# Layer 2's edge pass: target products issued one per step from two banks, comparisons made four groups ahead

### Which function is being tuned?

```python
h_prime = (x @ W + b).reshape(n, K, F_OUT)          # K = 8 heads, F_OUT = 32
h_src = jnp.sum(h_prime * a_src, axis=2)
h_trg = jnp.sum(h_prime * a_trg, axis=2)
e = h_src[src] + h_trg[trg]
e = jax.nn.leaky_relu(e, negative_slope=NEG_SLOPE)
e = e - jnp.max(e)
exp_e = jnp.exp(e)
denom = jax.ops.segment_sum(exp_e, trg, num_segments=n)
alpha = exp_e / (denom[trg] + 1e-10)
msg = h_prime[src] * alpha[:, :, None]
out = jax.ops.segment_sum(msg, trg, num_segments=n)
```

### What does the change do?

On TensorE each step's sum is now followed by one target product, that of the step three groups on, with a semaphore increment for each product; two banks (one of them taken from the six banks of the sums, which become five) take the products of even and odd groups, and the wait for the bank to be read is that of two groups before. The tile numbers of the next group are read into registers in the step with k == 4 of each group. The spreading of the maximum goes from step 5 to step 6 of a group. On VectorE the comparison is made four groups ahead and not three, at step 5 and not 6; the reading of the maximum goes from step 5 to 6 and the loading of the tile numbers from 6 to 4. Before the loop TensorE makes the products of three groups, VectorE four comparisons.

```diff
--- before.py
+++ after.py
@@ -3522,7 +3522,7 @@
 
 class Attend:
 
-    SLOTS, BANKS = 40, 6
+    SLOTS, BANKS = 40, 5
     LOW = -1e30
 
     def __init__(self, core, table, target, heads, total, outer):
@@ -3544,7 +3544,7 @@
         self.grown, self.same_set, self.scaled, self.summed, self.added, self.chain_sem = (
             ph.sem(n) for n in ("grown", "same_set", "scaled", "summed", "added", "chain"))
         self.banks = [ph.ps(f"bank{k}") for k in range(self.BANKS)]
-        self.near_bank, self.best_bank = ph.ps("near_bank"), ph.ps("best_bank")
+        self.near_banks, self.best_bank = [ph.ps(f"near_bank{k}") for k in range(2)], ph.ps("best_bank")
 
     def slots(self, g):
         first = g * GROUP % self.SLOTS
@@ -3566,19 +3566,27 @@
             mine = slice(g * GROUP * W, (g + 1) * GROUP * W)
             sp.dma_start(self.local_in[:, g % 2, :], self.core.local_rows[mine].partition_broadcast(P)).then_inc(self.marked[g % 2], 16)
 
-    def expand_pe(self, pe, g):
+    def expand_pe(self, pe, s):
         nc, heads = self.core.nc, self.heads
-        if g == 0:
-            self.pe_tiles = StepTiles(pe, "expand", self.core.step_tile)
-        self.pe_tiles.load(g)
-        pe.wait_ge(self.near_set, g + 1)
-        if g:
-            pe.wait_ge(self.taken, g)
-        for k in range(GROUP):
-            tile = self.pe_tiles.at(g * GROUP + k)
-            ins = nc.tensor.matmul(self.near_bank[:, k * heads:(k + 1) * heads], self.near[:, g % 2, k * W:(k + 1) * W],
-                                   self.target[:, bass.ds(tile, 1), :].rearrange("p o h -> p (o h)"), start=True, stop=True)
-        ins.then_inc(self.expanded, 1)
+        g, k = s // GROUP, s % GROUP
+        if k == 0:
+            pe.wait_ge(self.near_set, g + 1)
+            if g >= 2:
+                pe.wait_ge(self.taken, g - 1)
+        if k == 4 and g + 1 < GROUPS:
+            self.pe_tiles.load(g + 1)
+        tile = self.pe_tiles.at(s)
+        nc.tensor.matmul(self.near_banks[g % 2][:, k * heads:(k + 1) * heads], self.near[:, g % 2, k * W:(k + 1) * W],
+                         self.target[:, bass.ds(tile, 1), :].rearrange("p o h -> p (o h)"), start=True, stop=True).then_inc(self.expanded, 1)
+
+    def begin_pe(self, pe):
+        self.pe_tiles = StepTiles(pe, "expand", self.core.step_tile)
+        self.pe_tiles.load(0)
+        self.spread_pe(pe, -1)
+        for s in range(3 * GROUP):
+            self.expand_pe(pe, s)
+            if s // GROUP < 2 and s % GROUP == GROUP - 1:
+                self.spread_pe(pe, s // GROUP)
 
     def spread_pe(self, pe, g):
         nc = self.core.nc
@@ -3598,6 +3606,14 @@
             pe.wait_ge(self.added, s - self.BANKS + 1)
         nc.tensor.matmul(self.banks[s % self.BANKS][0:P, 0:D + self.heads], self.same[:, g % 2, k, :], self.rows[:, s % self.SLOTS, :],
                          start=True, stop=True).then_inc(self.summed, 1)
+
+    def step_pe(self, pe, s):
+        g, k = s // GROUP, s % GROUP
+        self.sum_pe(pe, s)
+        if s + 3 * GROUP < STEPS:
+            self.expand_pe(pe, s + 3 * GROUP)
+        if k == 6 and g + 2 < GROUPS:
+            self.spread_pe(pe, g + 2)
 
     def grow_act(self, act, g):
         nc, heads = self.core.nc, self.heads
@@ -3619,12 +3635,40 @@
         self.link(nc.vector.tensor_reduce(self.top[:, 0:1], self.best_bank[:, 0:W], AX.X, ALU.max))
         nc.vector.tensor_scalar(self.minus[:, 0:1], self.top[:, 0:1], -1.0, None, ALU.mult).then_inc(self.topped, 1)
         self.tiles = StepTiles(v, "attend", core.step_tile)
+        self.mark(v, 0)
+        self.mark(v, 1)
+        self.logits(v, 0)
+        self.highest(v, 0)
+        self.mark(v, 2)
+        self.logits(v, 1)
+        self.highest(v, 1)
+        self.mark(v, 3)
+        self.match(v, 0)
+        self.tiles.load(0)
+        for pair in range(GROUP // 2):
+            self.scale(v, pair)
+
+    def step_dve(self, v, s):
+        g, k = s // GROUP, s % GROUP
+        self.add(v, s)
+        if k % 2 == 0 and g + 1 < GROUPS:
+            self.scale(v, (s + GROUP) // 2)
+        if k == 1 and g + 2 < GROUPS:
+            self.logits(v, g + 2)
+        if k == 3 and g + 1 < GROUPS:
+            self.match(v, g + 1)
+        if k == 4 and g + 1 < GROUPS:
+            self.tiles.load(g + 1)
+        if k == 5 and g + 4 < GROUPS:
+            self.mark(v, g + 4)
+        if k == 6 and g + 2 < GROUPS:
+            self.highest(v, g + 2)
 
     def mark(self, v, g):
         nc, core = self.core.nc, self.core
         v.wait_ge(self.marked[g % 2], 16 * (g // 2 + 1))
         if g >= 2:
-            v.wait_ge(self.expanded, g - 1)
+            v.wait_ge(self.expanded, GROUP * (g - 1))
         nc.vector.tensor_scalar(self.near[:, g % 2, :], self.local_in[:, g % 2, :], core.row[0:P, 0:1], None, ALU.is_equal).then_inc(self.near_set, 1)
 
     def match(self, v, g):
@@ -3640,10 +3684,10 @@
         z = self.logit[:, g % 2]
         for s in range(g * GROUP, (g + 1) * GROUP):
             v.wait_ge(self.gathered[s % self.SLOTS], 16 * (s // self.SLOTS + 1))
-        v.wait_ge(self.expanded, g + 1)
+        v.wait_ge(self.expanded, GROUP * (g + 1))
         if g >= 2:
             v.wait_ge(self.grown, g - 1)
-        nc.vector.tensor_tensor(z, self.rows[:, self.slots(g), D:D + heads], self.near_bank[:, 0:GROUP * heads].rearrange("p (s h) -> p s h", h=heads),
+        nc.vector.tensor_tensor(z, self.rows[:, self.slots(g), D:D + heads], self.near_banks[g % 2][:, 0:GROUP * heads].rearrange("p (s h) -> p s h", h=heads),
                                 ALU.add).then_inc(self.taken, 1)
         v.wait_ge(self.taken, g + 1)
         link(nc.vector.scalar_tensor_tensor(z, z, 0.2, z, ALU.mult, ALU.max))
@@ -3694,18 +3738,9 @@
 
         @block.tensor
         def _(pe):
-            attend.spread_pe(pe, -1)
-            for g in range(2):
-                attend.expand_pe(pe, g)
-                attend.spread_pe(pe, g)
-            attend.expand_pe(pe, 2)
+            attend.begin_pe(pe)
             for s in range(STEPS):
-                g, k = s // GROUP, s % GROUP
-                attend.sum_pe(pe, s)
-                if k == 5 and g + 2 < GROUPS:
-                    attend.spread_pe(pe, g + 2)
-                if k == 7 and g + 3 < GROUPS:
-                    attend.expand_pe(pe, g + 3)
+                attend.step_pe(pe, s)
 
         @block.scalar
         def _(act):
@@ -3715,30 +3750,8 @@
         @block.vector
         def _(v):
             attend.begin(v, own[:])
-            for g in range(3):
-                attend.mark(v, g)
-                if g < 2:
-                    attend.logits(v, g)
-                    attend.highest(v, g)
-            attend.match(v, 0)
-            attend.tiles.load(0)
-            for pair in range(GROUP // 2):
-                attend.scale(v, pair)
             for s in range(STEPS):
-                g, k = s // GROUP, s % GROUP
-                attend.add(v, s)
-                if k % 2 == 0 and g + 1 < GROUPS:
-                    attend.scale(v, (s + GROUP) // 2)
-                if k == 1 and g + 2 < GROUPS:
-                    attend.logits(v, g + 2)
-                if k == 3 and g + 1 < GROUPS:
-                    attend.match(v, g + 1)
-                if k == 5 and g + 2 < GROUPS:
-                    attend.highest(v, g + 2)
-                if k == 6 and g + 3 < GROUPS:
-                    attend.mark(v, g + 3)
-                if k == 6 and g + 1 < GROUPS:
-                    attend.tiles.load(g + 1)
+                attend.step_dve(v, s)
 
 
 def gnn2_mix2(core):

```

### What did one profiled run look like?

The page is one execution under the profiler, slowest core; times in us unless marked ns, Lnnn a source line. Parts: engine busy times, 40 slices in busy tenths (PEclk is TensorE's granted clock), DMA queues, the critical chain, the costliest instruction groups (busy, mean ns, idle before and its releaser), DMA issues. The chain is left out here.

```text
span 7418.8 us, 70101 instructions
## 1 busy us (share of the span) xinstructions
PE 4495.4 (61%) x17738; PEld 3173.4 (43%) x17738; DVE 3488.4 (47%) x7098; ACT 982.0 (13%) x2171; POOL 2539.5 (34%) x2523
## 2 busy tenths in 40 slices
PE   0477754447945666466345727477749996777643
PEld 0244533335832222243234614365536774455433
DVE  6233444450033665698561245566662223566712
ACT  0121100002210000011022201000003332111111
POOL 2355567651013555100013110455520003665333
PEclk9877766668976555599667858666669997888766
DMA  2100023331116888544012210233330002222323
GB/s 80 43 2 2 2 69 92 91 95 46 38 28 197 265 265 265 155 148 128 23 53 76 70 43 0 69 98 99 99 71 1 0 0 71 77 76 75 78 76 102
DMA packets 417582, 605.91 MB, mean 82 GB/s; under 512 B 95425, under 2 KB 314546, under 8 KB 416869
## 3 DMA queue, kind: packets, MB, share of 16 engines
q0 software_dynamic: 144448, 324.12, 16.4%
q1 hardware_dynamic: 258118, 253.60, 10.7%
q10 hardware_dynamic: 14704, 24.49, 1.2%
HBM read 475.31 MB, written 127.02 MB: 81 GB/s over the span
## 5 line engine op out<-in xcount | busy, mean ns | idle before, releaser
L830 POOL DMA_INDIRECT m_rows<-support,far_at x440 | 463.9, 1054 | 1082.0 <-POOLq L96 791.5
L3559 POOL DMA_INDIRECT g_sp_rows<-h,src_at x440 | 440.4, 1001 | 555.9 <-POOLq L96 255.1
L2931 POOL DMA_INDIRECT g_sc_rows<-keyval,src_at x440 | 420.1, 955 | 481.1 <-DVE g1b_scores L2998 193.9
L488 POOL DMA_INDIRECT records<-record,place_at x416 | 417.0, 1002 | 404.4 <-issue 113.4
L2950 PE MATMUL g_sc_pair<-g1q_parts,g_sc_near 125*128 x1320 | 362.2, 412 | 279.5 <-DVE g_sc_rows L2994 227.0
L841 PE MATMUL g_sums_bank<-g_sums_rows,g_sums_same 128*125 128x256 f32 x880 | 314.9, 517 | 331.4 <-DVE g_sums_same L854 170.8
L830 POOL DMA_INDIRECT g_sums_rows<-h,far_at x440 | 444.6, 1011 | 199.9 <-issue 104.1
L841 PEld LDWEIGHTS g_sums_bank<-g_sums_rows,g_sums_same 128*125 128x125 f32 x880 | 214.1, 257 | 432.2 <-issue 193.3
L3599 PE MATMUL g_sp_bank<-g_sp_rows,g_sp_same 128*125 128x264 f32 x880 | 352.1, 568 | 3.3 <-DVE g_sp_same L3635 2.2
L3174 PE MATMUL g_sp_bank<-g_sp_rows,g_sp_same 128*125 128x260 f32 x880 | 261.6, 427 | 137.8 <-DVE g_sp_rows L3190 116.4
L878 DVE TENSOR_TENSOR g_total<-g_total,g_sums_bank 125x256 f32 x440 | 185.0, 420 | 337.5 <-PE g_sums_bank L841 115.4
(11 more groups left out here) (657 smaller groups left out, 9434.8 us busy)
## 6 DMA issues: line engine op xcount, KB each, us to landing
kept<-g_sc_rows SPq DMA_DIRECT2D x440, 128.0 KB
g_sp_rows<-kept SPq DMA_DIRECT2D x440, 128.0 KB
xnT<-sorted_rows SPq DMA_DIRECT2D x80, 256.0 KB
answer_rows<-f_answer SPq DMA_DIRECT2D x64, 256.0 KB
g_sc_local_in<-local_rows ACTq DMA_DIRECT2D x55, 250.0 KB
g_sp_local_in<-local_rows SPq DMA_DIRECT2D x55, 250.0 KB
sorted_rows<-zero SPq DMA_DIRECT2D x1, 8192.0 KB
f_W<-in_L_ffn_Wd SPq DMA_DIRECT2D x8, 1024.0 KB
```

The costliest lines, as they stand in the source:

```text
L488: nc.gpsimd.indirect_dma_start(core.records, bass.IndirectOffsetOnAxis(ap=core.place_at[:, t:t + 1], axis=0), core.record[:, t, :], None). ...
L830: nc.gpsimd.indirect_dma_start(self.rows[:, k, :], None, self.table, bass.IndirectOffsetOnAxis(ap=core.far_at[:, s:s + 1], axis=0)).then_i ...
L2931: nc.gpsimd.indirect_dma_start(rows[:, k, :], None, table, bass.IndirectOffsetOnAxis(ap=core.src_at[:, s:s + 1], axis=0)).then_inc(gathere ...
L3559: nc.gpsimd.indirect_dma_start(self.rows[:, k, :], None, self.table, bass.IndirectOffsetOnAxis(ap=core.src_at[:, s:s + 1], axis=0)).then_i ...
```

### What were the times without the change?

| what | value |
|---|---|
| median time, 3 runs | 7422.23 us |
| profiled execution: its own time | 7420.6 us |
| profiled execution: span in the profile | 7418.8 us |
| first to last gather start of this pass (L3559) | 4698.2 to 5438.5 us |
| first to last start of the sums (L3599 matmuls) | 4757.3 to 5489.0 us |
| sums of the whole pass, matmul (L3599) | x880, 352.1 us busy, mean 568 ns |
| target products of the whole pass, matmul (L3579) | x880, 188.3 us busy, mean 352 ns |
| gathers of the whole pass (L3559) | x440, 440.4 us busy, mean 1001 ns |
| comparison `mark` (L3628), 4850 to 5450 us | x44, mean 747 ns |

### What did the forecast say?

The prediction took GpSimd's gathers to bound the changed pass at 10.2 us a group: 55 x (13.64 - 10.2) = 189 us saved, 7233 us. Predicted: 7235 us, range 7195 to 7315.

### Faster or slower?

New time over old: 0.9862, so faster.

The kernel went from 7421.61 us (median of 6 runs) to 7318.72 us (median of 6 runs, 7311.12 to 7328.81): ratio 0.9862, 95% interval 0.9849 to 0.9874, 103 us less. The prediction was 7235 us, range 7195 to 7315: it forecast 187 us less, and the measured time lies just above the range.

The account below looks back on a forecast made before the run.

Parts of the forecast that it names:

- the ring: In the changed pass, TensorE waits for the comparison, 155.0 us, then VectorE for the first sum, 195.6 us.
- The ring breaks: In the pass, the change removes TensorE's wait for the comparison and VectorE's 4.4 us a group for the first sum.
- Both parts pay: In the pass, the earlier comparison and single products between sums together remove both waits; no separate sizes given.
- GpSimd sets the pace at 10.2 us a group: In the pass, GpSimd's gathers bring a group from 13.64 to 10.2 us, saving 189 us over 55 groups.
- The higher TensorE clock: In the pass, TensorE holds the higher clock and needs 6 to 7 us a group.
- TensorE at the half clock setting 11.7 us a group: Rival in the pass: TensorE's work at the half clock limits it, 7315 us in all; one chance in six.
- The way to slower: In the pass, single products break weight-load overlap: 2.3 us a step, 18.2 us a group, 7675 us; slower chance 0.03.

### Why was the prediction wrong?

The main cause of the measured outcome: the earlier comparison took TensorE's wait out of the ring, and the pass then ran into GpSimd's stream of gathers, which holds back TensorE's increments, at 11.86 us a group, down from 13.68 us. With the comparison moved a group earlier and nothing else, the kernel took 7266.2 us against 7373.8 us on the same chip, ratio 0.9855; the whole change gave 0.9862. With every second gather left out the changed kernel took 7210.3 us and a group 9.47 us; with the gathered rows half as wide and their number kept, the ratio to the kernel before stayed at 0.9863.

- **The ring breaks: right for TensorE, not for VectorE.** The prediction said that TensorE's wait for the comparison and VectorE's wait for the first sum behind it would go. TensorE's wait fell from 155.0 us in 600 us to 30.4 us in 400 us. VectorE's waits for TensorE fell only from 4.4 to some 2.7 us a group.
- **Both parts pay: wrong.** It gave the single products between sums and the earlier comparison the gain together. With the products of a group put back into one block the kernel took 7313.2 us, the same as with them spread (7318.7 us), and the earlier comparison alone gave the whole gain.
- **GpSimd sets the pace at 10.2 us a group: the step that failed.** The sum was 55 x (13.64 - 10.2) = 189 us; with 11.86 in it, it is 98 us, near the measured 103. The engine was named rightly in so far as its stream limits the pass: with half of the gathers a group takes 9.47 us. But 10.2 us is GpSimd at work without a rest, and it isn't full (275 us in 400). The prediction's own rows gave 10.4 us; each gather then cost 1.02 us and a gap of 0.31 us, 10.6 us for eight. What it put at nothing is GpSimd's wait for a TensorE sum that frees its slot. The trace of the kernel before has that wait, in a row that it doesn't use (4850 to 5450 us: total, times, longest):

```profile
POOL g_sp_rows L3559 <- PE g_sp_bank L3599: 172.2, 117, 4.3
```

Of it a pause of 1.70 us in place of 0.31 stayed, 43 times in 400 gathers, some 1.2 us a group. Together 11.8 us. This adds up GpSimd's own time and says where the 1.6 us went, not why the pause is there.
- **Why the pause.** In one group the addition began 5.5 us behind its sum's modelled end, and four sums' increments arrived within 0.25 us, 1.36 us behind the end of GpSimd's last gather. Of 29 such bunches in 400 us one came while a gather ran, and 25% of the increments came within 0.05 us of the modelled end. GpSimd stops because it needs one of the held increments to reuse a slot; VectorE, at some 9.2 us of work and gaps a group, waits some 2.6 us for the same ones. In the kernel before 99% were on time, and its trace couldn't warn of this: TensorE, waiting for the comparison and then at the products, ended 2 matmuls with an increment in the second halves (from 5.5 us on) of 28 streams of eight gathers, against 222 in the first halves. With only the comparison moved it ended 129 in the second halves of 30 streams, and none of their increments is recorded before the pause. With half the gathers 94% came on time and VectorE was 93% busy. That the gathers bring the lateness is shown by this; by which path in the chip, and why only from the middle of a stream on, is open, and so is whether GpSimd's pause must come for the increments to pass, since no run gave it pauses at other places.
- **The higher TensorE clock: wrong, and without effect.** The prediction expected about 0.96, as in layer 1's pass, and the measured clock was 0.64. With the comparison alone moved the clock was 0.74 and the gain the same. It gave one chance in six to TensorE at the half clock setting 11.7 us a group and 7315 us, which is nearly the measured time, but by luck, for its reason is refuted: with seven of eight products left out TensorE had 253 us of work in 400 us in place of 333, and the kernel took 7304 us, 10 us less than with all of them. The row of layer 1's pass also showed GpSimd at 0.00; that pass is no model for one with gathers.
- **The way to slower**, single products breaking the overlap of weight loads at 2.3 us a step and the half clock, didn't occur. The timeline has a step at 1.30 us at the half clock (sums start at 5199.89, 5201.19 and 5202.49) and at 0.67 us at the full clock (5208.84, 5209.51 and 5210.18). (Eight steps of 2.3 us are 18.4 us, not 18.2.)

### What carries over to other kernels?

When a wait is taken out of a ring, add up the next engine's stream with its gaps and pauses, its waits for a buffer included. Then ask whether the engine that is set free was ever seen at work beside that stream; here TensorE had nothing to report in the second half of a stream of gathers, and that hid what it meets there. Move one producer earlier before rebuilding the order of a whole engine: three changed lines gave all of the gain. If such a pass is to go below 11.8 us a group, fewer gathers must be issued in it, or their stream broken up, which no run tried; gathers of half the bytes don't help.

### What did the runs show of the hardware?

- In this pass TensorE's ends are reported microseconds late to the other engines while GpSimd issues indirect DMAs one behind the other, and then arrive 0.04 us apart (5212.82 to 5213.11 us). In streams of eight gathers with the products in one block, the increments recorded in the first 5.5 us are on time; of 273 ends in the rest of 63 such streams none is recorded before GpSimd pauses. The Trainium skill, "Perfetto Trace Analysis", section "Tensor Engine Instruction (MATMUL, LD_WEIGHTS)", says that the profiler estimates the matmul's end and that the semaphore update follows PSUM's acknowledgement. The trace agrees that the two can part: 0.014 us in the kernel before, 5.4 us in the example of the kernel after and up to 9.7 us in its pass.
- Layer 1's pass has no gathers on GpSimd, and there all 428 recorded increments of TensorE are on time in the kernel before (3135 to 3515 us).
- In the kernel after the half clock stayed through 26 us in which the trace has TensorE busy throughout, 5092 to 5118 us, and then the clock rose. Three rows of 2 us (columns as in the windows above):

```profile
5094.00:5096.00 2.00, 2.00 (x8) 1.68 (x7) 1.84 (x7) 0.00 (x0) 1.39 (x3) 0.50 0.29 80
...
5110.00:5112.00 2.00, 2.00 (x8) 1.45 (x6) 1.78 (x4) 0.00 (x0) 1.70 (x2) 0.50 0.29 74
...
5118.00:5120.00 2.00, 2.00 (x13) 1.83 (x14) 2.00 (x5) 0.00 (x0) 1.62 (x2) 1.00 0.42 95
```

In the kernel before, the clock rose within each group behind some 9 us of products and sums (5096 to 5106 us). What differs, the trace doesn't say.
